# First attention's products of probabilities and values on plain float32 operands

## The edit

The first attention's products of probabilities and values take the turned probabilities (pT) and the turned values (v_t) as plain float32, one product for each tile and quarter in place of three. ScalarE copies the turned values into v_t and frees their bank with that; VectorE's subtractions for v_lo and p_lo and ScalarE's copy p_hi are gone. The semaphore that the second attention's copies of probabilities count on begins at zero there, since the first attention no longer adds to it. The other products keep the three parts.

```diff
-            v_hi, v_lo = (sb(n, [P, TILES, P], F32R, first) for n in ("v_hi", "v_lo"))
+            v_t = sb("v_t", [P, TILES, P], of=first)
...
-            p_hi, p_lo = (sb(n, [P, TILES * GROUP, T], F32R, first) for n in ("p_hi", "p_lo"))
...
             def values(s):
 
-                pe.wait_ge(p_ok, s + 1)
+                pe.wait_ge(pT_ok, s + 1)
                 pe.wait_ge(s_evac, s * 4 + 4)
                 taken(("vT", s))
                 for t in range(TILES):
                     heads = slice(t * GROUP, (t + 1) * GROUP)
-                    for i, (v, p) in enumerate(((v_hi, p_hi), (v_lo, p_hi), (v_hi, p_lo))):
-                        for b in range(4):
-                            ins = nc.tensor.matmul(att[:, b, tile(t)], v[quarter(b), t, :], p[quarter(b), heads, :],
-                                                   start=i == 0, stop=i == 2)
+                    for b in range(4):
+                        ins = nc.tensor.matmul(att[:, b, tile(t)], v_t[quarter(b), t, :], pT[quarter(b), heads, :],
+                                               start=True, stop=True)
                 ins.then_inc(pv_full, 1)
...
+            def turned_out(s):
+                name = "vT", s
+                copy(v_t[:, :, :], full(name)[:, :].rearrange("p (t d) -> p t d", t=TILES))\
+                    .then_inc(ring_free[USE[name][0]], 1)
...
-                out = full(("vT", s))
-                copy(v_hi[:, :, :], out[:, :].rearrange("p (t d) -> p t d", t=TILES)).then_inc(v_hi_ok, 1)
+                turned_out(s)
                 refill("q3", s)
...
-                probs_hi(s, p_hi[:, :, :], pT[:, :, :])
...
-            def values_lo(s):
-                name = "vT", s
-                dve.wait_ge(v_hi_ok, s + 1)
-                src = ring[USE[name][0]][:, :].rearrange("p (t d) -> p t d", t=TILES)
-                free(name, tt(v_lo[:, :, :], src, f(v_hi[:, :, :]), ALU.subtract))
-
...
-            def probs_lo(g, p, whole, hi):
-                dve.wait_ge(p_hi_ok, g + 1)
-                tt(p, whole, f(hi), ALU.subtract).then_inc(p_ok, 1)
...
-                values_lo(s)
...
-                probs_lo(s, p_lo[:, :, :], pT[:, :, :], p_hi[:, :, :])
...
             def probs_lo2(u, h):
-                pool.wait_ge(p_hi_ok, soft2(u, h) + 1)
+                pool.wait_ge(p_hi_ok, u * 2 + h + 1)
```

More of the change, by code:

```diff
@@ L295, in build @@
         ha_hi_ok, ha_ok, ho_f_ok, ho_hi_ok, ho_ok = sems("ha_hi_ok ha_ok ho_f_ok ho_hi_ok ho_ok")
-        rope_part, rope_sum, qk_hi_ok, qk_ok, v_hi_ok = sems("rope_part rope_sum qk_hi_ok qk_ok v_hi_ok")
-        s_full, s_evac, sT_free, sub_ok, exp_ok, pT_ok, p_hi_ok, p_ok, softening = sems(
-            "s_full s_evac sT_free sub_ok exp_ok pT_ok p_hi_ok p_ok softening")
+        rope_part, rope_sum, qk_hi_ok, qk_ok = sems("rope_part rope_sum qk_hi_ok qk_ok")
+        s_full, s_evac, sT_free, sub_ok, exp_ok, pT_ok, p_hi_ok, softening = sems(
+            "s_full s_evac sT_free sub_ok exp_ok pT_ok p_hi_ok softening")
         pv_full, o_hi_ok, o_ok = sems("pv_full o_hi_ok o_ok")
```

## What the kernel has to compute

```python
q = apply_rope(lora_linear(x, wq, aq, bq, ...).reshape(B, Tt, 32, 128), positions, D, THETA)
k = apply_rope(lora_linear(x, wk, ak, bk, ...).reshape(B, Tt, 8, 128), positions, D, THETA)
v = lora_linear(x, wv, av, bv, ...).reshape(B, Tt, 8, 128)
logits = jnp.einsum('bqhgd,bkhd->bhgqk', qg, k) * scale     # 4 query heads per key head
p = jax.nn.softmax(jnp.where(mask, logits, ...), axis=-1)
o = jnp.einsum('bhgqk,bkhd->bqhgd', p, v).reshape(B, Tt, H * D)
return lora_linear(o, wo, ao, bo, adapter_indices)
```

## Baseline

| | |
|---|---|
| time, median of 3 runs | 1921.55 us (1920.84 to 1922.42) |
| the profiled execution's own time | 1917.7 us |
| its span | 1915.9 us |
| TensorE products busy | 1805.2 us, 94% of the span |
| VectorE busy | 1262.1 us, 66% |
| GpSimd busy | 1056.2 us, 55% |
| ScalarE busy | 852.8 us, 45% |
| mean granted TensorE clock | 0.957 |

### Profiler output for the unedited kernel

How to read it: one execution, slowest core, us unless ns; L and a number is a source line. 1 busy time by engine, 2 the same in 40 slices (tenths; PEclk the granted TensorE clock), 3 DMA queues, 4 the chain that set the end, 5 groups by cost and what they waited for, 6 DMA issues and landing times.

```text
span 1915.9 us, 29807 instructions
## 1 busy us (share of the span) xinstructions
PE 1805.2 (94%) x11680; PEld 1489.1 (78%) x11680; DVE 1262.1 (66%) x1886; ACT 852.8 (45%) x1480; POOL 1056.2 (55%) x760
## 2 busy tenths in 40 slices
PE   6689999999999999999999999999878989899887
PEld 5568888878888887888888788887767778788776
DVE  4897767677767767767767767776455755564632
ACT  4335443434444343444444344434456656465521
POOL 6456565656565566566566566655444546436340
PEclk9899999999999999999999999999877989989989
DMA  5222332332333233233232333322322122223211
GB/s 174 61 71 87 93 94 83 89 101 85 91 98 90 74 92 103 87 100 93 82 90 83 99 103 89 87 86 78 94 66 66 55 84 66 94 66 90 97 42 44
DMA packets 77754, 164.11 MB, mean 86 GB/s; under 512 B 8880, under 2 KB 9136, under 8 KB 76720
## 3 DMA queue, kind: packets, MB, share of 16 engines
q1 hardware_dynamic: 77616, 162.21, 28.5%
HBM read 153.78 MB, written 8.39 MB: 85 GB/s over the span
## 4 chain that ended last, share of the span: by engine, by line
PE 77%; DVE 10%; POOL 4%; ACT 3%; issue 3%; DMA 2%; POOLq 0%; SPq 0%; DVEq 0%; ACTq 0%
PE ring L435 22%; PE ring L436 22%; PE ring L437 22%; PE att L507 2%; POOL w_lo L1407 2%; PE ring L584 2%; PE att L572 2%; PE att L435 2%; PE ring L472 2%; PE att L437 2%; PE att L436 1%; DMA raw<-in_stream 1%; ACT sT L728 1%; POOL act_lo L1407 1%; DVE sc L1155 1%
## 5 line engine op out<-in xcount | busy, mean ns | idle before, releaser
L1407 POOL TENSOR_TENSOR w_lo<-raw,w_hi 128x512 fp32r<-128x512 f32 (+1 forms) x472 | 696.4, 1489 | 364.0 <-ACT w_hi L728 363.7
L435 PE MATMUL ring<-act_hi,w_hi 128*128 128x512 f32 x1200 | 483.6, 403 | 25.6 <-POOL w_lo L1407 15.5
L436 PE MATMUL ring<-act_hi,w_lo 128*128 128x512 f32 x1200 | 476.4, 397 | 0.0
L437 PE MATMUL ring<-act_lo,w_hi 128*128 128x512 f32 x1200 | 474.8, 396 | 0.0
L728 ACT ACTIVATE w_hi<-raw 128x512 fp32r<-128x512 f32 (+1 forms) x472 | 308.4, 677 | 103.7 <-DMA raw<-in_stream 63.4
L1407 POOL TENSOR_TENSOR q_lo<-roping,q_hi 128x512 fp32r<-128x512 f32 x128 | 165.9, 1296 | 243.1 <-ACT q_hi L728 243.1
L435 PEld LDWEIGHTS ring<-act_hi,w_hi 128*128 128x128 f32 x1200 | 231.7, 193 | 78.4 <-issue 16.3
L435 PE MATMUL ring<-o_hi,w_hi 128*128 128x512 f32 x704 | 277.8, 395 | 11.0 <-DVE o_lo L1109 8.7
L436 PE MATMUL ring<-o_hi,w_lo 128*128 128x512 f32 x704 | 275.6, 391 | 0.0
L437 PE MATMUL ring<-o_lo,w_hi 128*128 128x512 f32 x704 | 275.5, 391 | 0.0
L728 ACT ACTIVATE q_hi<-roping 128x512 fp32r<-128x512 f32 x128 | 80.9, 632 | 425.3 <-DVE roping L1104 425.3
(11 more groups left out here) (125 smaller groups left out, 2638.4 us busy)
## 6 DMA issues: line engine op xcount, KB each, us to landing
raw<-in_stream SPq DMA_DIRECT2D x232, 320.0 KB, 2.9
raw<-in_stream SPq DMA_DIRECT2D x240, 256.0 KB, 2.7
raw<-in_xT SPq DMA_DIRECT2D x16, 256.0 KB, 2.7
y_T<-y_acc SPq DMA_DIRECT2D x4, 1024.0 KB, 4.9
raw<-y_T SPq DMA_DIRECT2D x16, 256.0 KB, 3.1
x<-in_xT SPq DMA_DIRECT2D x16, 256.0 KB, 3.8
out_T<-x SPq DMA_DIRECT2D x3, 1024.0 KB, 6.3
out_T<-x SPq DMA_DIRECT2D x4, 256.0 KB, 2.1
```

Of the source, the lines that this page charges most:

```text
L435: nc.tensor.matmul(out, w[0], x[0], start=start, stop=False)
L436: nc.tensor.matmul(out, w[1], x[0], start=False, stop=False)
L437: return nc.tensor.matmul(out, w[0], x[1], start=False, stop=stop)
L1407: return nc.gpsimd.tensor_tensor(out, whole, f(hi), ALU.subtract)
```

## Timing with the edit

Faster: a run takes 0.81% less time than it did.

The kernel after the change takes 1905.7 us (median of five runs, 1901.96 to 1910.62) against 1921.55 us before; the ratio is 0.9919, with a 95% interval from 0.9901 to 0.9937. It is 15.9 us faster, where 14 us slower was forecast.

What follows compares the result with a forecast made beforehand. TensorE was taken to bound the kernel: sixteen plain products at 1.76 us against twelve rounds at 1.32 make it 14 us slower over 32 steps, with 0.4 us at most from freed engines; predicted 1935 us, between 1905 and 1962.

Steps and rivals of the forecast that it cites:

- What bounds the stage: Where the change acts, TensorE bounds the kernel; it idled 11.4 us over 31 steps for nothing the profile shows.
- The price of a plain product: First attention's probabilities-values products: sixteen at 0.11 us each, 1.76 us per step, 0.44 us more than twelve rounds.
- The term that was put at +14 us: Sixteen plain products in place of twelve float32r rounds: 0.44 us more per step, 14 us slower over 32 steps.
- the case of two rounds: Four quarters side by side, a plain round costing two of today's: 0.88 us per step for 1.32, 14 us earlier, 1907.5 us.
- four rounds: A round of four plain products costs four of today's rounds, giving the same 14 us slower; held the likeliest.
- The freed engines off the path: VectorE's lost subtractions and ScalarE's lost copies of probabilities lie off the path: 0.4 us at most.

## Afterwards

### Why the prediction was wrong

The change made the kernel 15.9 us faster, mainly because one plain float32 product of 32 rows and 128 columns is two passes that follow one another as closely as float32r passes do, so that a step needs 8 rounds in place of 12 (a round is one pass on each of the four quarters of the rows, side by side, and a new one begins every 0.11 us). The burst of products fell from 1.49 to 1.10 us in each of 32 steps, on an engine that is on the critical path nearly throughout this stage. With this part of the change alone the kernel took 1909.8 us beside 1922.4 us before, 12.6 us less (8.8 to 14.0 by the interval).

**What bounds the stage: mostly right.** The prediction said that TensorE bounds the kernel where the change acts. Inside a chunk the distance from one burst to the next fell from 39.13 us (577.39 to 616.52) to 38.78 us (570.38 to 609.16), 0.35 of the 0.39 us that the burst itself lost.

**The price of a plain product: the step that failed.** The prediction knew of no plain product of this shape, took the nearest plain row, a turning (a transpose by TensorE) of 128 rows and 128 columns at 0.11 us, and charged it to each of the 16 products of a step, one after the other: 1.76 us, 0.44 more than the old twelve rounds. But a turning is one record in the trace, one pass, and fills all rows of the array; a plain product here is two passes on a quarter of the rows, and four quarters run side by side. The measured price is two rounds of 0.11 us for four products, 0.055 us each, half of what was charged: 0.88 us per step. The term that was put at +14 us would be -12.5 us over 32 steps; the trace with the plain products alone shows 10.1 us of it, since the first two distances between bursts and the last are not set by the burst and the others fell by 0.36 us on average. That running side by side sets the price was tested by its removal: with the plain products issued quarter by quarter, passes on the same rows begin 0.11 us apart, the burst grows to 2.75 us and the kernel takes 1948.9 us.

The prediction named the case of two rounds as its strongest other side and gave 1907.5 us for it. Its mechanism is what came; that the time came so close (1905.7) is in part luck, since the burst gave less than the 14 us of that case and the freed engines, put at 0.4 us at most, gave the rest. It held four rounds likelier on the price of the turnings alone.

**Why a plain round is no dearer here.** A float32r product of 512 columns takes 0.23 us, and one of 128 columns takes 0.11 us, not a quarter of 0.23. This was seen directly with the three float32r products issued quarter by quarter: on the same rows they begin 0.11 us apart, like the plain ones. On these short products float32r has no advantage per pass, and plain float32 pays two passes against three. What sets the 0.11 us, the 128 columns or the load of weights that stands before each pass (a record of 187 ns), no run here separates. With 512 columns the advantage is there: with the scores on plain float32 (one product in place of three), each of the two passes took 0.43 us, the scores of a step 3.43 us where twelve float32r products take 2.76 (12 x 0.23), and the kernel became 21.5 us slower than after the change.

The Trainium skill's page "FP8 and Floating Point Precision", section "TensorE Precision Notes", counts four passes through the array for true FP32. This case's traces have two records for such a product, not four. If the four passes are read as four times the time of a float32r product, the trace roughly agrees on 512 columns, 2 x 0.43 = 0.86 us against 0.23 us, a factor of 3.7; on 128 columns the measurement differs, 2 x 0.11 us against 0.11 us, a factor of two, and the measurement decides.

**The freed engines off the path: wrong.** The prediction gave 0.4 us at most for the subtractions and the copy that went, since TensorE waited only 0.4 us for them right before the products. That is too narrow a reading: a subtraction also delays what its engine does next. In the first two steps VectorE builds tables and the chain runs through it, where a copy and a subtraction cost 1.30 to 1.36 us each time; at the first step of each later chunk the chain passes through VectorE's softmax again, and the distance between bursts fell there by 0.7 us more than the burst gives. With this split work (ScalarE's copy and VectorE's subtractions for the hi and lo parts) gone and the three products kept, the kernel took 1914.3 us beside 1922.4, 8.1 us less (ratio 0.9949 to 0.9973). From the first copy of the scores to the last burst the traces give 10.1 us for the plain products alone, 5.4 us for the split work alone, and 16.4 us for both.

### What to carry to other kernels

Price a product by its passes and by what shares the array with it: for products on a quarter of the rows, count rounds of four, not single products, and don't charge them a row of full height. In time, splitting float32 into three float32r products pays on 512 columns (0.69 against 0.86 us) and not on these products of 32 rows and 128 columns (three rounds against two), so look at the width before copying the split from one product to the next. Whether an engine's work is off the path is to be asked for all that it does behind that work, stage by stage, and not only for the instruction that reads its result.

### What the runs showed of the hardware that was not expected

Float32r products of 128 columns on the same rows follow each other at 0.11 us, half and not a quarter of the 0.23 us on 512 columns. The order of issue alone moves the burst of 32 plain passes from 1.10 to 2.75 us: passes on the same rows follow each other at 0.11 us, passes on four quarters share that time.

With the 48 float32r products quarter by quarter, TensorE had records under way all the time, mostly on one quarter of the rows. In the step around 627 us the granted clock was 1.00, the level of 2.4 GHz, in the first 2.63 us of the burst and 0.52 in the next 3.08 us; the full-height projections behind it still ran at 0.50, the level of 1.2 GHz, for the 3.15 us read. With the plain passes in that order, the burst at 626 us kept 1.00. What makes the difference wasn't tested.
